# Transformer block on one core: attention written out step by step, a share of its row sums added by DMAs, and a last stage that asks for all its rows at once

**Trace summary.** The page is one execution under the profiler, slowest core; times in us unless marked ns, Lnnn a source line. Parts: engine busy times, 40 slices in busy tenths (PEclk is TensorE's granted clock), DMA queues, the critical chain, the costliest instruction groups (busy, mean ns, idle before and its releaser), DMA issues. The chain is left out here.

```text
span 1998.1 us, 47942 instructions
## 1 busy us (share of the span) xinstructions
PE 1763.1 (88%) x17921; PEld 901.6 (45%) x17922; DVE 1564.2 (78%) x1629; ACT 1258.4 (63%) x1604; POOL 191.8 (10%) x203
## 2 busy tenths in 40 slices
PE   6895899999999999999999999762589999999953
PEld 3452333433434334334344343461457667666641
DVE  6666899999999999999999999858935454454544
ACT  2443899898998998989989989443422222222212
POOL 6001000000000000000000000000022323323221
PEclk9998999999999999999999999855589999999985
DMA  1222000000000000000000000190011111111135
GB/s 53 58 74 51 24 10 9 12 10 11 20 2 21 10 11 12 10 11 20 2 21 10 11 12 10 66 355 0 0 32 42 39 39 42 39 40 42 37 109 167
DMA packets 54851, 77.22 MB, mean 39 GB/s; under 512 B 9120, under 2 KB 39408, under 8 KB 54672
## 3 DMA queue, kind: packets, MB, share of 16 engines
q1 hardware_dynamic: 45120, 47.21, 7.9%
q0 software_dynamic: 9552, 27.54, 4.4%
HBM read 44.04 MB, written 17.69 MB: 31 GB/s over the span
## 5 line engine op out<-in xcount | busy, mean ns | idle before, releaser
L625 DVE TENSOR_TENSOR sums<-sums,Pb 128x2048 f32<-128x2048 f32 x432 | 989.3, 2290 | 38.6 <-ACT Pb L568 22.8
L568 ACT ACTIVATE Pb<-ps 128x1024 f32<-128x1024 f32 x1024 | 963.5, 1056 | 83.1 <-PE ps L444 61.3
L444 PE MATMUL ps<-Q,K 98*32 98x512 f16 x8216 | 563.4, 381 | 40.9 <-ACT Pb L568 23.3
L453 PE MATMUL ps<-Pb,V 128*32 128x512 f32 x4096 | 532.2, 594 | 0.0
L444 PEld LDWEIGHTS ps<-Q,K 98*32 98x32 f16 x8216 | 205.3, 96 | 509.3 <-issue 262.1
L1058 PE MATMUL ps<-WX,xt 128*128 x1704 | 272.6, 309 | 10.5 <-issue 8.6
L1113 ACT ACTIVATE hT<-ps 128x512 f16<-128x512 f32 (+1 forms) x142 | 61.9, 487 | 340.4 <-PE ps L1065 340.4
L1141 DVE TENSOR_TENSOR hT<-ps,hT 128x512 f16<-128x512 f32 (+1 forms) x142 | 72.6, 552 | 192.4 <-ACT hT L1113 192.4
L1058 PEld LDWEIGHTS ps<-WX,xt 128*128 128x128 f16 x1704 | 147.2, 97 | 131.8 <-issue 30.8
L453 PEld LDWEIGHTS ps<-Pb,V 128*32 128x32 f32 x4096 | 126.9, 111 | 103.0 <-issue 0.9
L1075 PE MATMUL ps<-W2X,hT 128*128 x1278 | 151.3, 273 | 1.2 <-ACT hT L1113 1.2
(11 more groups left out here) (210 smaller groups left out, 1291.2 us busy)
## 6 DMA issues: line engine op xcount, KB each, us to landing
WX<-in_w SPq DMA_DIRECT2D x16, 682.0 KB, 11.1
Y<-expert_out POOLq DMA_DIRECT2D x16, 512.0 KB, 5.3
K<-kl SPq DMA_DIRECT2D x96, 64.0 KB, 2.0
Q<-X SPq DMA_DIRECT2D x192, 32.0 KB, 1.8
W2X<-in_w SPq DMA_DIRECT2D x8, 640.0 KB
xin<-in_x SPq DMA_DIRECT2D x8, 512.0 KB, 3.4
xres<-in_x SPq DMA_DIRECT2D x8, 512.0 KB, 3.4
normed<-XH SPq DMA_DIRECT2D x4, 1024.0 KB, 14.3
```

The lines of the kernel that those rows point to most:

```text
L444: m = pe.matmul(ps[r * D:(r + 1) * D, score_banks(h) + b], K8[0:KR, f * HALF + j, t * P + r * D:t * P + (r + 1) * D], Q8[0:KR, f, j, :], s ...
L453: m = pe.matmul(ps[j * D:(j + 1) * D, bank(f)], V[:, t, (f * HALF + j) * D:(f * HALF + j + 1) * D], Pb[:, i % NP, j], start=t == 0, stop=t ...
L568: s.activation(Pb[:, i % NP, 2 * a:2 * a + 2], ps[:, at:at + 2], ACT.Exp).then_inc(expd, 1)
L625: v.tensor_tensor(sums[:, f], sums[:, f], Pb[:, i % NP], ALU.add).then_inc(v_sum, 1)
```

**Timings so far.**

| what | before |
|---|---|
| median of 3 runs | 2003.26 us |
| the profiled execution's own time | 1999.86 us |
| its span | 1998.1 us |
| attention, about 240 to 1290 us | PE, DVE and ACT busy 782.7, 771.0 and 735.8 us of the 800 us from 400 to 1200 |
| 1300 to 1350 us (start of the routing) | DMA engines busy all the time, 345 GB/s |
| 1925 to 1998 us (mostly `combine`) | DVE busy 30.0 us of 73, granted clock 0.52, 175 GB/s |
| device memory read, written | 44.04 MB, 17.69 MB |

**Computes.**

```python
x = x + conv(ln_c(x))            # 8 heads of 32 channels, l2-normed q and k
# conv: qkv = w_qkv @ x ; attn = softmax(q k^T * temperature) over all 4096 keys
#       out = w_proj @ (attn @ v)
t = tokens(x)                    # (4096, 256)
t = t + ffn(ln_t(t))             # router, top 2 of 8 experts, gated by their probabilities
# ffn: y_e = w2[e] @ (silu(w1[e] @ t) * (w3[e] @ t)), hidden size 682
return from_tokens(t)            # (1, 256, 64, 64)
```

**Patch.** The hardware loops of the attention are gone: all 512 steps are written out. The ring `Pb` has seven buffers instead of four. Of each half's 32 tiles, those at steps 5, 9, 13, 17, 22 and 26 are now added up in `dsums` by DMAs that GpSimd issues, the first a copy and the others accumulating, each waiting for the one before it; a seventh DMA adds `dsums` to `sums`. VectorE adds the other 26 (the first two in one operation), and TensorE's matmuls against `ones` on single tiles are gone. Q is copied to `q_dram` and read from there; the tokens go out to `x1_dram`, chunk by chunk, and are read back ahead of the experts' weights; their statistics are taken during the attention. `combine` loads all of Y at once on SP's queue, has four buffers and four banks, copies two tiles at a time and stores 512 columns at a time.

```diff
-    NP = 4
-    PE_TILES = ((16, 20, 24, 28), (10, 16, 22, 28))
+    NP = 7
+    AT_TAKE, AT_TOTAL, AT_DENS, AT_DEN = 1, 8, 10, 11
+    DMA_TILES = (5, 9, 13, 17, 22, 26)
...
+            @block.gpsimd
+            def _(g):
+                for hf in range(HALFS):
+                    for k, t in enumerate(DMA_TILES):
+                        i = hf * NT + t
+                        if k:
+                            g.wait_ge(dma_sum, 16 * (hf * ND + k))
+                        elif hf:
+                            g.wait_ge(whole, 16 * hf)
+                        g.wait_ge(expd, 2 * i + 2)
+                        if k:
+                            g.dma_start(flat(dsums[:]), flat(Pb[i % NP]), accum_op=ALU.add).then_inc(dma_sum, 16)
+                        else:
+                            g.dma_start(dsums[:], Pb[i % NP]).then_inc(dma_sum, 16)
+                    if hf < LAST:
+                        g.wait_ge(dma_sum, 16 * ND * (hf + 1))
+                        g.wait_ge(v_sum, VH * (hf + 1))
+                        g.dma_start(flat(sums[:, hf % 2]), flat(dsums[:]), accum_op=ALU.add).then_inc(whole, 16)
...
                 def total(hf):
+                    pe.wait_ge(att_copied, hf + 1)
+                    if hf < LAST:
+                        pe.wait_ge(whole, 16 * (hf + 1))
...
-                            m = pe.matmul(ps[j * D:(j + 1) * D, bank(1 - f)], ones[:, 0:D], Pb[:, i % NP, j], start=t == mine[0], stop=t == mine[-1])
...
-                chunk(0, first=True)
-                with pe.Fori(1, NW) as n:
-                    chunk(n)
+                for i in range(STEPS):
+                    hf, t = divmod(i, NT)
+                    pe.wait_ge(expd, 2 * i + 1)
+                    scores(2 * i + 3)
+                    if i:
+                        values(i - 1)
+                    pe.wait_ge(expd, 2 * i + 2)
+                    scores(2 * i + 4)
+                    if hf:
+                        leftovers(hf - 1, t)
...
+                    if i >= NP:
+                        s.wait_ge(pv_done, i - NP + 1)
+                        if (i - NP) % NT in DMA_TILES:
+                            s.wait_ge(dma_sum, 16 * carried(i - NP))
+                        else:
+                            s.wait_ge(v_sum, added(i - NP))
...
+                for m in range(NW):
+                    sp.dma_start(X1[:, m * TW:(m + 1) * TW], x1_v[:, m * TW:(m + 1) * TW]).then_inc(x1_in[m], 16)
...
 def combine(nc, sb, sem, ps, ident, X1, gate, expert_out, out_v):
-    NB = 3
+    NF, NO = 4, 4
...
+            @block.sync
+            def _(sp):
                 for n in range(NW):
-                    if n >= NB:
-                        g.wait_ge(fin_r, (n - NB + 1) * TW)
                     for i in range(2):
-                        g.dma_start(Y[:, n % NB, i], out_of[i][:, n * TW:(n + 1) * TW]).then_inc(y_in[n % NB], 16)
+                        sp.dma_start(Y[:, n, i], out_of[i][:, n * TW:(n + 1) * TW]).then_inc(y_in[n], 16)
+                for n in range(NW):
+                    sp.wait_ge(o_cp, (n + 1) * TW // 2)
+                    sp.dma_start(out_v[:, :, n * W:(n + 1) * W], fo[:, n]).then_inc(o_out, 16)
```

More of the change, by code:

```diff
@@ L69, in build, with phase_a @@
             q_first = sem("q_first", ab)
[L70 to L75, removed]
+            phase_a(nc, ab, sb, sem, ps, x_v, wqkv, wproj, temp, rw, ident, ones, sel, rwt, wpt, K8, V, QS, shh, Q8, q_first)
+            phase_b(nc, sb, sem, ps, x_v, ident, ones, sel, wpt, K8, V, QS, late, Q8, q_dram, x1_v, st, mv, q_first)
+        phase_c(nc, sb, sem, ps, ident, rwt, x1_v, mv, w1, w2, w3, normed, expert_out, out_v)
+def phase_a(nc, ab, sb, sem, ps, x_v, wqkv, wproj, temp, rw, ident, ones, sel, rwt, wpt, K8, V, QS, shh, Q8, q_first):
     with ExitStack() as c:
@@ L362, in _, with phase_b, added, carried @@
                 spread(NW - 1)
-def phase_b(nc, sb, sem, ps, x_v, ident, ones, sel, wpt, K8, V, QS, Q8, X1, st, mv, q_first):
-    STEPS = 2 * NT
-    HALVES = 2 * STEPS
-    NP = 4
-    AT_TAKE, AT_TOTAL, AT_ADD = 1, 3, 4
-    AT_DEN, AT_INVERT, AT_TURN, AT_NORM = 5, 6, 8, 8
-    AT_PROJ, AT_X1, AT_SUMS = (9, 12), (11, 14), 30
-    PE_TILES = ((16, 20, 24, 28), (10, 16, 22, 28))
-    SETS = 3
-    def summed(i):
-        return sum(k % NT not in PE_TILES[k // NT] for k in range(i))
-    VH = summed(NT)
+def phase_b(nc, sb, sem, ps, x_v, ident, ones, sel, wpt, K8, V, QS, late, Q8, q_dram, x1_v, st, mv, q_first):
+    HALFS = 2 * NW
+    STEPS = HALFS * NT
+    LAST = HALFS - 1
+    NP = 7
+    SETS = 3
+    AT_TAKE, AT_TOTAL, AT_DENS, AT_DEN = 1, 8, 10, 11
+    AT_INVERT, AT_TURN, AT_NORM = 12, 15, 16
+    AT_PROJ, AT_X1, AT_STAT = (18, 20, 23, 25), (22, 27), 29
+    DMA_TILES = (5, 9, 13, 17, 22, 26)
+    ND = len(DMA_TILES)
+    VH = NT - ND - 1
+    def added(i):
+        hf, t = divmod(i, NT)
+        return hf * VH + max(1, sum(a not in DMA_TILES for a in range(t + 1)) - 1)
+    def carried(i):
+        hf, t = divmod(i, NT)
+        return hf * ND + sum(a <= t for a in DMA_TILES)
@@ L393, in phase_b, with of_late @@
-        x_in, scored, expd, pv_done, v_sum, pesum_copied, totalled, den_added, den_ps, den_rec, att_copied, att_t, att_ready, proj_ps, x1_ready, stat = [
-            sem(n, c) for n in ("xr_in", "scored", "expd", "pv_done", "v_sum", "pesum_copied", "totalled", "den_added", "den_ps", "den_rec", "att_copied", "att_t",
-                                "att_ready", "proj_ps", "x1_ready", "stat")]
+        at = [0]
+        def of_late(n):
+            at[0] += n
+            return late[:, at[0] - n:at[0]]
@@ new lines, in phase_b @@
+        Pb = [PbE[:, i] for i in range(NP - 2)] + [of_late(HALF * W).rearrange("p (j w) -> p j w", j=HALF) for _ in range(2)]
+        xres = of_late(CK * W).rearrange("p (k w) -> p k w", k=CK)
+        x1s = of_late(TW * C).rearrange("p (t c) -> p t c", t=TW)
+        att, dens = of_late(W), of_late(W)
+        O = of_late(TW * C).rearrange("p (t k j d) -> p t k j d", t=TW, k=CK, j=HALF)
+        q_in = [sem(f"q_in{f}", c) for f in range(2)]
+        aggr = sem("aggr", c)
+        dumped = [sem(f"dumped{i}", c) for i in range(3)]
@@ L397, in bank @@
+        x_in, x1_out, scored, expd, pv_done, v_sum, dma_sum, whole, totalled, dens_copied, den_ps, den_rec, att_copied, att_t, att_ready, proj_ps, x1_ready, stat = [
+            sem(n, c) for n in ("xr_in", "x1_out", "scored", "expd", "pv_done", "v_sum", "dma_sum", "whole", "totalled", "dens_copied", "den_ps", "den_rec", "att_copied",
+                                "att_t", "att_ready", "proj_ps", "x1_ready", "stat")]
         def bank(f):
@@ L400, in score_banks @@
         def score_banks(h):
-            return 2 * (h % HALVES % SETS)
+            return 2 * (h % SETS)
         with nc.Block() as block:
@@ L408, in load_q @@
                         for j in range(HALF):
[L409 to L415, removed]
-                load_x(0)
[L417 to L424, removed]
@@ L426, in _, with load_x, store_x1 @@
-                sp.wait_ge(scored, HALVES * (NW - 1) + 2 * NT)
-                load_q(NW - 1, 0)
-                sp.wait_ge(x_in, 16 * NW)
+                            sp.dma_start(Q8[r * D:(r + 1) * D, f, j, :], q_dram[j * D:(j + 1) * D, n, a, f, :]).then_inc(q_in[f], 16)
+                def load_x(n):
+                    sp.dma_start(xres, x_v[:, :, n * W:(n + 1) * W]).then_inc(x_in, 16)
+                def store_x1(n):
+                    sp.dma_start(x1_v[:, n * TW:(n + 1) * TW, :], x1s).then_inc(x1_out, 16)
@@ new lines, in _ @@
+                for r, a in enumerate((HI, LO, HI)):
+                    for j in range(HALF):
+                        sp.dma_start(Q8[r * D:(r + 1) * D, 1, j, :], QS[j * D:(j + 1) * D, 0, a, 1, :]).then_inc(q_in[1], 16)
+                for i, (a, b) in enumerate(((1, 2), (2, 4), (4, NW))):
+                    sp.dma_start(q_dram[:, a:b], QS[:, a:b]).then_inc(dumped[i], 16)
+                for i in range(3):
+                    sp.wait_ge(dumped[i], 16)
+                load_x(0)
+                for n in range(NW):
+                    if n:
+                        sp.wait_ge(proj_ps, TW * n)
+                        load_x(n)
+                        sp.wait_ge(x1_ready, 2 * n)
+                        store_x1(n - 1)
+                    if n + 1 < NW:
+                        for f in range(2):
+                            sp.wait_ge(scored, (2 * n + f + 1) * 2 * NT)
+                            load_q(n + 1, f)
@@ new lines, in _, with flat @@
+                sp.wait_ge(x1_ready, 2 * NW)
+                store_x1(NW - 1)
+                sp.wait_ge(x1_out, 16 * NW)
+            @block.gpsimd
+            def _(g):
+                def flat(a):
+                    return a.rearrange("p j w -> p (j w)")
+                for hf in range(HALFS):
[14 more added lines that the diff above has]
+                        g.dma_start(flat(sums[:, hf % 2]), flat(dsums[:]), accum_op=ALU.add).then_inc(whole, 16)
```

(229 more changed lines are left out.)

126 lines of the change are left out of this document (35 added, 91 removed).

**Predicted.** TensorE and VectorE were taken to set the attention's pace together, with ScalarE nearly full. From 2003 us, minus 41 (attention), minus 25 (last stage), plus 3 (tokens cost 12, statistics return 9), it forecast 1940 us, between 1895 and 1990.

**Outcome.** Change in run time: -3.6%.

| | before | after |
|---|---|---|
| median | 2001.68 us (4 runs) | 1930.9 us (4 runs, 1928.38 to 1931.38) |
| ratio, 95% interval | | 0.9641, 0.9625 to 0.9656 |
| profiled execution's own time, span | 1999.86, 1998.1 us | 1928.38, 1926.5 us |

The account below looks back on a forecast made before the run.

Parts of the forecast that it names:

- TensorE's matmuls against ones leave, and the attention gives back 41 us: Attention: 49.6 us of matmuls leave, TensorE falls from 2.04 to about 1.91 us a step; 512 steps return about 41 us.
- scores and exponentials stay coupled through three pairs of banks, so I count 2.00 us a step: Attention: this coupling holds the step of two exponentials at 2.00 us, down from 2.08, with ScalarE as full as TensorE.
- VectorE's additions fall from 27 to 25 a half: Attention: VectorE's additions, 2.29 us each, fall to 1.79 us a step, 1.85 with its other work.
- the ring of seven: Attention: seven buffers let VectorE and the DMAs lag; no time of its own was given.
- The last stage gives back 25 us: Last stage: all of Y asked for at once and stores four times as large turn about 70 us into 45.
- Tokens through memory cost 12 us: Ahead of the experts' weights: reading 4 MB of tokens at 345 GB/s costs about 12 us.
- statistics return 9: Token statistics: moving them into the attention returns about 9 us.
- The strongest way to the other side: Attention: accumulating DMAs of 12 us make a half's chain 84 us, over its 64; kernel about 2270 us; slower 0.15.

**Why the sum held while two of its terms did not.**

The prediction was 1940 us, faster; the measured time is 1930.9 us, 71 us below before. It added four terms: 41 us from the attention, 25 from the last stage, 12 lost and 9 returned around the routing. The main cause is the attention: its exponentials span 1004.8 us instead of 1062.5, 57.7 us less, because TensorE and VectorE both have less to do in each step. That the total came within 9 us is in part luck: the attention gave 17 us more than its term, and the 9 us of statistics did not come.

**TensorE's matmuls against ones leave, and the attention gives back 41 us: right in kind, too small.** That TensorE's relief is needed is shown by putting its work back: with matmuls of zeros on the same eight tiles of a chunk, and everything else as in the changed kernel, the time rose from 1930.9 to 1970.95 us, the step from 1.97 to 2.05 us and the attention by 42.1 us. The step that failed is "scores and exponentials stay coupled through three pairs of banks, so I count 2.00 us a step": the measured step is 1.97, and 0.03 us on 512 steps is 15 of the missing 17 us. No row stood behind the 2.00. ScalarE's idle time before its exponentials fell from 64.0 us in 800 to 30.2.

**VectorE's additions fall from 27 to 25 a half: counted, but its weight not seen.** I let the ring of seven take up VectorE's lag and gave its relief no time of its own. Giving VectorE 27 additions again, in the changed kernel, cost 51 us (1982.0), 43.6 of them in the attention. TensorE waited 25.2 us there for heads that VectorE normalised late, and the lower granted clock behind these waits took up to 14 us more (an estimate: one less the clock, summed over stretches of 5 us). So either relief, with the other taken back, left only a part of the 57.7 us: TensorE's 14.1 and VectorE's 15.6, each with the long ring and without loops. Before, the instructions of a step add up to about 2.05 us on TensorE and 2.03 on VectorE (an estimate from their mean times in the trace), so relieving one leaves the other; the DMA additions lighten both. What the ring of seven, the missing loops and the later places of the work that is woven into the next half add was not separated. The gain does not come from the loops or from a ring of five by themselves: with the loops written out in the kernel before, the time rose to 2010.39 us, and with a fifth buffer on top to 2019.4.

**The last stage gives back 25 us: right, 25.3.** It went from 64.8 to 39.5 us. ScalarE's waits of 41.3 us for stores of single tiles are gone, and the DMA engines are busy 95% of the stage. I named loading all of Y at once and the larger stores as causes without dividing them. With the loads back in a ring of three the kernel took 1935.08 us, so the loads are worth about 5 us and the rest of the new stage, stores and buffers, about 20, by subtraction.

**Tokens through memory cost 12 us, statistics return 9: the first right, the second wrong.** Routing took 11.6 us longer. The weights come behind the 4 MB of tokens: the first reduction over a weight starts 37.0 us into the routing instead of 26.0, and the DMA engines run full in both kernels (first line before, second after; the last two numbers are their busy share and GB/s):

```profile
1289.00:1345.00 56.00, 37.93 (x192) 37.79 (x192) 36.67 (x59) 22.36 (x45) 3.13 (x9) 0.51 1.03 364
...
1232.00:1300.00 68.00, 38.10 (x192) 37.86 (x192) 36.87 (x51) 22.42 (x45) 3.18 (x9) 0.50 1.03 362
```

The step that failed is that moving the statistics into the attention returns about 9 us: from the last exponential to the routing the time grew by 2.1 us instead of shrinking by 9. The trace before shows why:

```profile
1277.88 9.23 DVE L636 BATCH_NORM_STATS2 st<-X 128x6 f32<-128x256 f32 x28
...
1287.08 0.60 ACT L543 ACTIVATE X<-ps 128x512 f32<-128x512 f32 x1 [2.98 <-PE ps L494]
```

The 9.2 us of statistics ran on VectorE while TensorE projected the last chunk, whose copy started at 1287.08 us; they were off the path, so moving them returned nothing.

**The strongest way to the other side did not happen.** It was that seven chained DMAs of a half take longer than the half, and it needed accumulating DMAs of 12 us; they took a median 7.5 us from issue to landing, and with the plain copy at their head about 50 us of a half's 63. (Its price of 2270 us is a little high by its own terms: 20 us too many in each of 16 halves, on 1940, are 2260.)

How the profile should have been read: TensorE is busy 782.7 us of 800 before, 794.4 after and 774.1 with work taken out, so its busy share hardly tells these kernels apart. The Trainium skill, "Perfetto Trace Analysis", section "Identifying the Most-Contended Engine", says that matmul busy time does not show how close TensorE is to its roofline, while occupancy is a fair measure for ScalarE and VectorE. The trace agrees: TensorE stood at 99% after the change, and taking away as much work again as the change had taken returned only 14 us (1916.65), with ScalarE at 777.3 us of 800.

**What to carry to other kernels.**

When two engines are within a few hundredths of a microsecond of each other per step, moving work off one returns little until the other is relieved too (here 14 and 16 us alone, 58 together); price each engine's step and take from all that stand above the next limit. A longer ring by itself let the slow engine fall behind (2019.4 us with five buffers, 2010.39 with four): if work that other engines need stands in its queue, the wait comes back there. Work that is to be moved must first be shown to be on the path, as the 9.2 us of statistics were not.

**What the runs showed of the hardware.**

In the changed kernel an accumulating DMA of 1 MB between two buffers on the chip took a median 7.5 us from issue to landing, and the plain copy of the same size, the first of each half, 4.7 us. GpSimd spent 0.86 us on issuing each accumulating one, 0.55 us on the copy. That accumulation is issued from GpSimd is also what the Trainium skill says ("DMA: Bandwidth & Descriptors", section "Rules for kernel authors"); every accumulating DMA of this kernel is, so no run here shows another way.

A short wait of TensorE can cost more than its length. With the loops written out and a ring of five in the kernel before, TensorE waited 2.8 us for VectorE's row sums at 750 us, and then ran eight short matmuls; the stretches around it (busy us of PE, PEld, DVE, ACT and POOL with their instructions, granted clock, DMA share, GB/s):

```profile
745.00:750.00 5.00, 5.00 (x68) 1.66 (x60) 4.79 (x3) 4.90 (x7) 0.00 (x0) 1.00 0.00 0
750.00:755.00 5.00, 2.20 (x20) 1.66 (x12) 4.90 (x4) 1.92 (x3) 0.00 (x0) 0.83 0.00 0
755.00:760.00 5.00, 5.00 (x38) 1.73 (x42) 4.89 (x4) 2.04 (x3) 0.00 (x0) 0.50 0.01 3
760.00:765.00 5.00, 5.00 (x64) 1.83 (x60) 3.96 (x7) 4.49 (x6) 0.00 (x0) 0.98 0.00 0
```

TensorE was busy 2.20 us of the stretch with the wait, and in the next one the granted clock is 0.50, the 1.2 GHz level: 38 matmuls instead of 68, and ScalarE did 2.04 us of work instead of 4.90. With the loops written out and four buffers no stretch of 5 us from 240 to 1230 us had a clock below 0.9; with five, 13 had. This is part of what a VectorE that is late by a few microseconds in each chunk cost beyond its own additions. The Trainium skill, "TensorE: Matmul & The Clock Gate", section "Part 1: The HAM clock gate", says that the throttled state is the default and that activity releases it; the trace agrees, with a clock of 0.50 behind the wait and of 0.98 in the stretch after.
